# An attention and expert-layer kernel: regrouping the steps of the attention stage's beat

## What was changed

- The four score groups get a bank each, all in one order of the work: the scores are written together, and the transposes of a group go back into the bank that its scores came from. Buffers `mx`, `shifted` and `probT` go from two to four.
- The values of all four groups of a tile are multiplied together, one beat after its scores. The router and the ranks of the experts write to the bank of the values instead of that of the outputs.
- K's projection is TensorE's first work of a beat, V's follows the scores, one beat later than K's. The transposes of the normed x move into the beat that uses them.
- Steps M and R become one (M), with the second norm moved into V, so that the pipeline has one beat fewer. VectorE does the small operations of choice and slots in a row behind the four groups, and the last of them (the slots) at the head of the next beat, ahead of the maxima.
- GpSimd issues the first two scatters of a tile between the rotation of k and that of q, and the other two after the reciprocal deviations.
- The writes of the blank rows are spaced by three per beat instead of two, and their end is awaited at the head of beat 4's scatters.

The diff, cut to its core:

```diff
{CUT}
```

More of the change, by code:

```diff
@@ L301, in run @@
                 return step(i, p, half, on, base)
-            everything = set("LABVMRE")
+            everything = set("LABVME")
             for i in range(5):
@@ L313, in pipeline @@
             total = None if start is None else start + full * (TILES - 6)
-            for i in range(TILES - 1, TILES + 5):
+            for i in range(TILES - 1, TILES + 4):
                 n = run(i, i % 2, i // 2, stages(i), total)
@@ L457, in step @@
                     rotate(i, k_sb, k_cos, k_sin, k_rot, kparts_ready, k_ready)
+                if "E" in on:
+                    if isinstance(i, int) and i == 4:
+                        pool.wait_ge(blank_rows, 16 * 8)
+                    pool.wait_ge(rowvals_ready, i - 3)
+                    alone(pool)
+                    pool.wait_ge(slot_ready, i - 3)
+                    alone(pool)
+                    dispatch(p, range(2))
+                if "A" in on:
                     pool.wait_ge(q_in, i + 1)
@@ L509, in x_tile, with copy_rows @@
                 return x_all[:, bass.ds(i, 1), :].rearrange("p o d -> p (o d)")
+            def copy_rows(n, ks):
+                for k in ks:
+                    m = a.copy(rows[:, n, k, 0:DIM], xh2[:, n, :])
+                return m
             def step(i, p, half, on):
                 q = 1 - p
[L513 to L525, removed]
                 if "A" in on:
-                    act.wait_ge(kv_done, i + 1)
+                    act.wait_ge(k_done, i + 1)
                     reached(act, kparts_ready, i)
@@ L529, in step @@
                     a.copy(k_sb[:], ps_kv[:, 0:256]).then_inc(k_in, 1)
[L530 to L533, removed]
-                if "M" in on:
[L536 to L539, removed]
+                if "B" in on:
+                    act.wait_ge(v_done, 2 * i)
+                    if not isinstance(i, int) or i >= 3:
+                        act.wait_ge(av_done, 2 * (i - 2))
+                    for h in range(2):
+                        r = slice(h * SEQ, (h + 1) * SEQ)
+                        m = a.copy(v_pair[r, q, :, :, h, 0:HD],
+                                   ps_kv[r, 256:512].rearrange("p (b n d) -> p b n d", b=2, d=HD))
+                    m.then_inc(v_ready, 1)
@@ new lines, in step @@
+                if "L" in on:
+                    act.dma_start(ctxT[:, q, :], ctxT_d[:, bass.ds((i + 1) * P, P)]).then_inc(ctx_in[q], 16)
+                if "M" in on:
+                    if not isinstance(i, int) or i >= 5:
+                        act.wait_ge(scattered[q], 16 * TOPK * (half + (-2 if p == 0 else -1)))
+                    act.wait_ge(xh2_ready, i - 2)
+                    copy_rows(q, range(2))
+                if "A" in on:
+                    turned_x(i)
+                if "M" in on:
+                    act.wait_ge(x2T_done, i - 2)
+                    reached(act, router_done, i - 3)
+                    a.copy(xh2T[:].rearrange("p c t -> p (c t)"), ps_c[:, 0:256]).then_inc(xh2T_ready, 1)
@@ L540, in step @@
+                if "B" in on:
+                    exp_group(i - 1, 0)
+                    exp_group(i - 1, 1)
                 if "A" in on:
@@ L543, in step @@
                     a.copy(q_sb[:], ps_q[:, 256:512]).then_inc(q_in, 1)
+                    act.wait_ge(kT_done, i + 1)
+                    if not isinstance(i, int) or i >= 2:
+                        act.wait_ge(max_ready, GROUPS * (i - 1))
+                    kmask_part(i, p, range(0, 1))
+                if "V" in on:
+                    act.wait_ge(aT_done, i - 1)
+                    reached(act, wo_done, i - 2)
+                    a.copy(attnT[:].rearrange("p c t -> p (c t)"), ps_c[:, 0:256]).then_inc(attnT_ready, 1)
+                if "M" in on:
+                    reached(act, chosen_ready, i - 3)
+                    act.wait_ge(nmx_ready, i - 2)
+                    a.activation(expl[:], ps_o[:, ROUTER:ROUTER + EXPERTS], ACT.Exp, bias=nmx[:, 0:1],
+                                 accum_out=esum[:, 0:1]).then_inc(expl_ready, 1)
+                if "A" in on:
+                    kmask_part(i, p, range(1, 2))
+                if "B" in on:
+                    exp_group(i - 1, 2)
+                if "A" in on:
+                    kmask_part(i, p, range(2, HR)).then_inc(kmask_ready, 1)
+                if "B" in on:
+                    exp_group(i - 1, 3)
+                if "A" in on:
+                    act.wait_ge(qT_done, i + 1)
+                    a.copy(qT[:, p].rearrange("p c t -> p (c t)"), ps_q[:, 0:256]).then_inc(qT_ready, 1)
+                if "V" in on:
+                    act.wait_ge(shift_ready, i + 2)
+                    reached(act, rowvals_ready, i - 3)
+                    reached(act, x2T_done, i - 3)
+                    normed(xh2[:, p, :], x_tile(i + -2), 1).then_inc(xh2_ready, 1)
                 if "L" in on:
@@ L547, in step @@
                     normed(xhat[:], x_tile(i + 1), 0).then_inc(xhat_ready, 1)
-                if "B" in on:
-                    exp_group(i - 1, 0)
                 if "M" in on:
[L551 to L590, removed]
+                    copy_rows(q, range(2, TOPK)).then_inc(rowvals_ready, 1)
             act.wait_ge(shift_ready, 1)
@@ L735, in link @@
                     ch.sync()
-                B, V, M, R, L = (x in on for x in "BVMRL")
+                B, V, M, E, L = (x in on for x in "BVMEL")
                 q = 1 - p
[L739 to L747, removed]
@@ new lines, in step @@
+                if M:
+                    dve.wait_ge(expl_ready, i - 2)
+                    alone(dve)
+                    link(v.max(top8[:], expl[:]))
+                    alone(dve)
+                    ch.after(v.max_index(idx8[:], top8[:], expl[:]))
+                    ch.after(v.tensor_reduce(wsum[:], top8[:, 0:TOPK], AX.X, ALU.add))
+                    ch.sync()
+                    ch.after(v.tensor_copy(idxf[:], idx8[:, 0:TOPK]))
+                    ch.after(v.scalar_tensor_tensor(wclip[:], esum[:], 1e-12, wsum[:], ALU.mult, ALU.max))
+                    ch.sync()
+                    ch.after(v.reciprocal(rwsum[:], wclip[:]))
+                    with nc.allow_low_precision(reason="zeros and ones"):
+                        v.tensor_tensor(chosen[:], iota_e.unsqueeze(1).to_broadcast([P, TOPK, EXPERTS]),
+                                        idxf[:].unsqueeze(2).to_broadcast([P, TOPK, EXPERTS]), ALU.is_equal).then_inc(chosen_ready, 1)
@@ new lines, in step @@
+                if V:
+                    ch.after(v.bn_aggr(mv[:, 1], stats[:, 1]))
+                if L or V:
+                    ch.sync()
+                    v.tensor_scalar(var[:, both], mv[:, both, 1], EPS, None, ALU.add).then_inc(var_ready, 1)
+                if M:
+                    dve.wait_ge(rank_done, i - 2)
+                    ch.after(v.tensor_tensor(total[:], ps_o[:, RANK + EXPERTS:RANK + 2 * EXPERTS], over[:], ALU.add))
+                    v.tensor_tensor(place[:], ps_o[:, RANK:RANK + EXPERTS], over[:], ALU.add).then_inc(rank_read, 1)
+                    if not isinstance(i, int) or i >= 5:
+                        dve.wait_ge(scattered[q], 16 * TOPK * (half + (-2 if p == 0 else -1)))
@@ new lines, in values @@
+            def values(i, p):
+                pe.wait_ge(prob_ready, GROUPS * (i + 1))
+                pe.wait_ge(v_ready, i + 1)
+                reached(pe, attn_ready, i)
+                reached(pe, rank_read, i - 1)
+                for g in range(GROUPS):
+                    for j in range(PPG):
+                        pair = (j // 2) * (PAIRS // 2) + g * 2 + j % 2
+                        for b in range(2):
+                            q = slice(b * SEQ, (b + 1) * SEQ)
+                            m = mm(ps_o[q, pair * 18:(pair + 1) * 18], probT[:, g, j, q],
+                                   v_pair[:, p, b, pair].rearrange("p h d -> p (h d)"))
+                            if g == GROUPS - 1 and j == PPG - 1:
+                                m.then_inc(av_done, 1)
@@ L1048, in step @@
                 if "B" in on:
-                    values(i - 1, q, 1)
-                if "L" in on:
-                    turn_x(i + 1)
+                    turn(i - 1, 3)
+                if "M" in on:
+                    pe.wait_ge(chosen_ready, i - 2)
+                    for part_of, cols in ((tri, RANK), (ones_bf, RANK + EXPERTS)):
+                        for k in range(TOPK):
+                            m = mm(ps_o[:, cols:cols + EXPERTS], part_of[:], chosen[:, k, :], start=k == 0, stop=k == TOPK - 1)
+                    m.then_inc(rank_done, 1)
+                if "A" in on:
+                    pe.wait_ge(q_ready, i + 1)
+                    alone(pe)
+                    two_transposes(ps_q, q_rot).then_inc(qT_done, 1)
                 if isinstance(i, int) and i == 1:
```

287 lines of the change are left out of this document (109 added, 178 removed).

## The computation

```python
def xattn(x, ctx, pos, ctx_pos, Wq, Wkv, Wout, bout):
    q = (x @ Wq).reshape(b, n, 32, 8)
    k, v = jnp.split(ctx @ Wkv, 2, axis=-1)
    q, k = apply_axial_rope(q, pos), apply_axial_rope(k, ctx_pos)
    w = softmax(einsum('bqhd,bkhd->bhqk', q, k) / sqrt(8))
    return einsum('bhqk,bkhd->bqhd', w, v).reshape(b, n, 256) @ Wout + bout

x = x + xattn(layernorm(x), ctx, ...)
h = layernorm(x)
top_v, top_i = top_k(softmax(h @ gate_weight.T), 4)      # normalised over the four
x = x + sum over the four experts of  top_v * (silu(h @ gate.T) * (h @ up.T)) @ w2.T
```

## Baseline

| | |
|---|---|
| median of 3 runs | 520.97 us (517.11 to 529.04) |
| profiled execution, its own time | 520.49 us |
| its span | 518.3 us |
| PE, DVE, ACT, POOL busy | 385.3, 314.5, 260.9, 240.3 us |
| TensorE weight loads busy | 280.4 us |
| mean granted clock of TensorE | 0.908 |

### Profiler output for the unedited kernel

How to read it: one execution, slowest core, us unless ns; L and a number is a source line. 1 busy time by engine, 2 the same in 40 slices (tenths; PEclk the granted TensorE clock), 3 DMA queues, 4 the chain that set the end, 5 groups by cost and what they waited for, 6 DMA issues and landing times.

```text
span 518.3 us, 14215 instructions
## 1 busy us (share of the span) xinstructions
PE 385.3 (74%) x3904; PEld 280.4 (54%) x3904; DVE 314.5 (61%) x1102; ACT 260.9 (50%) x775; POOL 240.3 (46%) x318
## 2 busy tenths in 40 slices
PE   3799888888888888988521988788888878787300
PEld 2477666666666666666310655556666556565100
DVE  3265688888888788886671544445444444444087
ACT  4465664665656556662311555555555555555200
POOL 4433354666666546662452154444444444444400
PEclk9999998998999899996755899999999999999855
DMA  7999642344444111001113877768767666665299
GB/s 211 339 336 306 216 149 63 154 157 152 168 157 157 46 46 46 31 32 42 44 72 120 232 231 218 218 180 240 209 204 217 198 198 189 161 161 148 65 414 362
DMA packets 68141, 89.26 MB, mean 172 GB/s; under 512 B 10741, under 2 KB 60680, under 8 KB 67088
## 3 DMA queue, kind: packets, MB, share of 16 engines
q1 hardware_dynamic: 54944, 64.69, 41.5%
q0 software_dynamic: 7680, 16.93, 9.1%
q10 hardware_dynamic: 5488, 7.28, 3.9%
HBM read 57.07 MB, written 35.98 MB: 180 GB/s over the span
## 4 chain that ended last, share of the span: by engine, by line
PE 33%; issue 20%; DVE 16%; SPq 11%; POOL 5%; ACT 5%; DMA 4%; another core or an unknown queue 4%; ACTq 1%; DVEq 0%; POOLq 0%
PE bank L924 24%; SPq L377 6%; PE bank L928 5%; PE bank L956 3%; POOL rows_d L435 3%; DVE shared L722 2%; SPq L366 2%; POOL rstd L420 2%; DVE gu_sb L900 2%; SPq L283 1%; DMA gu_sb<-res_d 1%; PE bank L1077 1%; DMA shared<-rows_d 1%; DVE gu_sb L908 1%
## 5 line engine op out<-in xcount | busy, mean ns | idle before, releaser
L924 PE MATMUL bank<-shared 128*64 128x18 f32 (+2 forms) x2304 | 151.9, 297 | 3.3 <-DVE attn L808 0.7
L477 POOL DMA_INDIRECT res_d<-shared x96 | 94.6, 986 | 115.6 <-ACT shared L627 100.2
L924 PEld LDWEIGHTS bank<-shared 128*64 128x64 f32 (+1 forms) x2304 | 111.9, 139 | 32.6 <-issue 19.4
L435 POOL DMA_INDIRECT rows_d<-rows,slot_i x64 | 63.1, 985 | 70.0 <-DVE slot_i L856 55.1
L878 DVE SCALAR_TENSOR_TENSOR hid<-bank,shared,silu 128x96 f32<-128x96 f32 x96 | 30.5, 317 | 79.7 <-ACT silu L620 56.7
L928 PE MATMUL bank<-const,shared 128*128 128x128 f32 x288 | 54.2, 300 | 32.9 <-DMA shared<-rows_d 22.8
L613 ACT COPY shared<-gu_sb 128x384 f32 x96 | 48.5, 507 | 30.6 <-DMA ids<-rows_d 16.0
L716 DVE TENSOR_REDUCE mx<-bank 128x8 f32<-128x512 f32 x64 | 43.9, 686 | 32.7 <-PE bank L924 32.7
L928 PEld LDWEIGHTS bank<-const,shared 128*128 128x128 f32 x288 | 32.1, 147 | 55.4 <-issue 49.2
L866 DVE COPY shared<-bank 128x256 f32<-128x256 f32 x96 | 36.5, 420 | 36.7 <-PE bank L928 16.9
L924 PE MATMUL bank<-shared,hidT 96*64 96x256 f32 x384 | 51.4, 381 | 4.1 <-ACT hidT L608 4.1
(11 more groups left out here) (118 smaller groups left out, 580.4 us busy)
## 6 DMA issues: line engine op xcount, KB each, us to landing
shared<-in_w SPq DMA_DIRECT2D x192, 96.0 KB
rows_d<-blank SPq DMA_DIRECT2D x8, 1560.0 KB, 11.6
shared<-rows_d SPq DMA_DIRECT2D x48, 260.0 KB
gu_sb<-in_gu SPq DMA_DIRECT2D x8, 1536.0 KB
gu_sb<-res_d SPq DMA_DIRECT2D x8, 512.0 KB, 12.1
gu_sb<-res_d ACTq DMA_DIRECT2D x8, 512.0 KB, 12.3
out<-gu_sb ACTq DMA_DIRECT2D x8, 256.0 KB, 8.4
x_all<-in_x SPq DMA_DIRECT2D x1, 1792.0 KB, 10.0
```

The source lines that it names most:

```text
L435: g.indirect_dma_start(rows_d, bass.IndirectOffsetOnAxis(ap=slot_i[:, q, k:k + 1], axis=0), rows[:, q, k, :], None).then_inc(scattered[q], 16)
L477: g.indirect_dma_start(res_d, bass.IndirectOffsetOnAxis(ap=xb[:, u // 2, u % 2, COL_DEST:COL_DEST + 1].bitcast(I32), axis=0), yb[:, u % NB ...
L924: return t.matmul(out, lhsT, rhs, start=start, stop=stop)
```

## Expected

The prediction took engines waiting for each other to set the first stage's beat, with no engine full. From 521 us it took 10 us for shorter beats and 5 us for the drain: 506 us, range 496 to 518.

## Timing with the edit

New time over old: 1.0122, so slower.

The kernel after the change took 526.75 us (median of 10 runs, 523.81 to 530.16), the kernel before 521.16 us in the same comparison. The ratio is 1.0122, with a 95% interval of 1.0077 to 1.0166: the change makes the kernel 1.2% slower. The ratio compares only executions in the chip's faster state, so it differs a little from the quotient of the two medians. The forecast was 506 us.

What follows compares the result with a forecast made beforehand.

Steps and rivals of the forecast that it cites:

- The length of a beat before: First stage, steady beat of the kernel before: taken as 135.57 - 119.81 = 15.76 us, with no engine full in it.
- the forecast of 14.9 us for the new beat: First stage, steady beat after the change: 0.85 us less than before, over some 12 full beats, 10 us gained.
- The length of a beat after: First stage: second loop, VectorE's shift through ScalarE's norms and copies, then TensorE up to the ranks, summed to 15 us.
- The way to the other side: First stage: second loop over 16 us, k's copy behind norms or scatters holding row copies; about 522 us; no separate chance.
- VectorE's wait for the scores: First stage: 14.1 us over 135 us, 1.6 us a beat, most of it to go with a bank per group.
- the 1 us that the prediction set against the gain: VectorE, each beat: small operations in a row, each waiting for the one before, estimated to cost about 1 us.
- The prediction's other wait: ScalarE, first stage: 17.8 us over 135 us, 2.1 us a beat, said to be for the last group's transposes.
- One beat fewer: Drain of the first stage: loses a beat, slots 6.3 us apart, counted as 5 us saved because the merged step is longer.
- The second stage: The kernel's part after the first stage: predicted unchanged, with no gain or loss in the sum.

## Afterwards

### Why the prediction was wrong

**The main cause.** The change puts ScalarE's copy of k out of its bank, for which TensorE waits early in the beat before v's projection, behind two norms that wait for VectorE's shift. TensorE stands idle 2.4 us at the head of each beat (22.0 us in nine beats), and its granted clock falls behind that from 1.00 to 0.50 for 3.4 or 6.8 us in eight beats of nine. With the hole filled by unused transposes, all waits left as they are, the clock stayed at 1.00 over eight beats, a steady beat went from 15.37 to 14.64 us, and the kernel took 521.08 us instead of 526.75 us: the whole loss, back to the kernel before (a ratio of 0.9998 to it, 0.9960 to 1.0035). Moving k's copy ahead of the norms gave 522.0 us, moving the value matmuls into the hole 519.35 us. So the hole is the cause of the slowdown, and most of its price was the clock: filling it leaves the wait in place and still recovers the loss.

**The length of a beat before: the largest error of the sum.** The prediction took 15.76 us, the distance of one operation in two neighbouring beats of the trace. The mean over the eight steady beats from 102.72 to 220.41 us is 117.69 / 8 = 14.71 us. The beat taken as typical held a stretch of half clock, as these windows of the kernel before show; TensorE was idle just ahead of it (length, busy time of PE, PEld, DVE, ACT and POOL, then the clock, the DMA share and GB/s):

```profile
125.00:126.00 1.00, 0.04 (x2) 0.02 (x1) 1.00 (x5) 0.44 (x2) 0.07 (x1) 1.00 0.36 133
126.00:127.00 1.00, 1.00 (x3) 0.82 (x4) 1.00 (x8) 1.00 (x3) 0.00 (x0) 0.50 0.01 0
127.00:128.00 1.00, 1.00 (x4) 0.82 (x3) 0.84 (x4) 0.06 (x1) 0.00 (x0) 0.50 0.00 0
```

The next two beats were 14.2 and 14.3 us long (the same operation stands at 135.57, 149.75 and 164.03). Two of the eight steady beats held such a stretch and took 16.0 and 15.9 us; the other six had a mean of 14.29 us. Against 14.71 us, the forecast of 14.9 us for the new beat would have meant about 2 us lost over 12 beats, not 10 us gained. With that one number put right, the prediction's own sum comes to about 518 us.

**The length of a beat after: the loop was named rightly, the clock was left out.** The prediction named the loop from VectorE's shift over ScalarE's norms and k's copy to TensorE and back, and summed it to 15 us. At full clock it is shorter: 14.10 us in the one steady beat whose clock stayed up, and at most 14.64 us with the hole filled, where the extra work held v's projection back by another 0.3 to 0.6 us. The mean beat is 15.37 us because half-clock stretches came on top, and no term of the sum stood for them.

**The way to the other side that the prediction gave** was this loop with k's copy behind the norms, half a microsecond more per beat, and a time of 522 us. Its mechanism is the one that happened, without the clock, and the beats cost about what it says: 5.3 us over eight of them. (Its loop of over 16 us was counted from the beat of 15.76 us.) It was 5 us too low above all because it still counted on a drain 5 us shorter, where the end of the stage grew by 4.2 us. It was called the strongest rival, and yet its 522 us lay outside the stated range, which ended at 518 us. The prediction named another possible cause of it, scatters that hold the row copies. Two of ScalarE's four row copies did wait for scatters, 10.2 us in five beats, but these two stand behind k's copy in its list, so they did not make the hole; what their wait cost was not tested.

**VectorE's wait for the scores: right, and worth little.** The wait of 14.1 us in 135 us went. In the kernel after, VectorE waits elsewhere instead: 5.2 us for values, 6.1 us for the router, 4.0 us for its exponential. With the value matmuls moved into the hole and six unused transposes ahead of them, the clock was 0.98 and a beat 14.17 us, and of these waits only that for the exponential kept its size (3.6 us in eight beats). VectorE is busy 99.43 of 113.35 us there, 12.4 us a beat against 12.2 us before. So it idles 1.7 us a beat instead of 2.5; the 1 us that the prediction set against the gain, for small operations in a row, was not measured apart. The beat is 0.54 us shorter than the mean beat of before, and that kernel took 516.87 us, 0.8% less than before. Not all of this is the reordering: the seven beats of it whose clock stayed up have a mean of 14.10 us, against 14.29 us for the six such beats of the kernel before. The rest is that the clock falls less often. Which step bounds the beat at 14.17 us was not tested. The prediction's other wait, ScalarE's 17.8 us, is not for the last group's transposes: line 502 of the kernel before copies the transposes of the next tile's normed x. No term of the sum hung on it.

**One beat fewer: wrong.** The drain was to save 5 us. From the end of the eight steady beats to the load of the experts' numbers, which opens the second stage, it took 63.49 us instead of 59.25 us. The prediction read the drain's beat from the last two tiles' slots, 6.3 us apart; the step before that had taken 11.1 us (slots at 255.00 and 266.07). The last two are 10.1 us apart now:

```profile
269.03 0.17 DVE L755 CAST slot_i<-slot_k 128x4 int32<-128x4 f32 x1
...
279.12 0.17 DVE L755 CAST slot_i<-slot_k 128x4 int32<-128x4 f32 x1
```

The merged step holds the chain of two old ones: norm, transposes, router, choice, ranks, slots. While the pipeline drains nothing else covers it. In that chain ScalarE's row copies, which wait for an earlier tile's scatters to land, stand between the tile's norm and the copy that its router needs:

```profile
267.37 0.69 PE L923 MATMUL bank<-const,xh 128*128 128x128 f32 x2 [3.09 <-ACT xh L507]
...
270.19 0.71 ACT L514 COPY rows<-xh 128x256 f32<-128x256 f32 x2 [2.27 <-DMA rows_d<-rows,slot_i]
...
271.23 1.12 PE L919 MATMUL bank<-gate_sb,xh2T 128*128 128x64 f32 x4 [3.16 <-ACT xh2T L547]
```

That is read from the trace; no run moved it. What the runs do show is that the hole explains only a part: in the four kernels with the hole filled, used or taken away the same stretch took 60.4 to 61.7 us, still 1.1 to 2.4 us more than before. The end of the attention stage thus gave back 4.2 us, and its start, 2.7 us sooner, did not make up for it.

**The second stage: taken as unchanged, and it is not quite.** From the load of the experts' numbers to the end it took 238.6 us in the trace of before, and 240.5 to 243.1 us in the traces of all five kernels with the new order. Its code is the same, so something that the first stage leaves behind may make it longer; no run looked at it, and the cause is open.

### What to carry to other kernels

Take the length of a pipeline's beat as the mean over many beats, and look at the granted clock of the beats that you measure by: one beat can hold a clock stretch that its neighbours do not. When a change reorders the lists of several engines, follow each early need of the matmul engine back through the other engine's list, and ask which late result stands ahead of it there; a copy of 0.36 us behind the wrong wait cost more here than the banks per group had saved. An idle stretch of TensorE had a second price here, the clock after it, and filling it with work that nobody reads is a quick test of how large that price is; check in the trace that the filling is not longer than the wait.

### What the runs showed of the hardware

With a hole of about 2.4 us on TensorE in each beat the granted clock fell behind eight of nine holes. With no hole, but three gaps of 0.2 to 0.6 us inside the value matmuls of each beat, it fell in six of eight beats. In the kernel before, it fell behind an idle stretch of 0.96 us. The Trainium skill's page "TensorE: Matmul & The Clock Gate", section "Part 1: The HAM clock gate (the "warmup" mystery)", says that a hardware monitor sets the gate by how busy the engine has been recently, and that its two states pass half or all of the pulses. By that rule the filled hole should hold the clock, and the trace agrees: 1.00 over eight beats, against 0.85 with the hole.

Not expected was that a long run of small matmuls stops by itself. Directly behind the 32 matmuls of the scores, 29 of the 64 value matmuls ran and then came gaps of 0.26, 0.54 and 0.54 us with no semaphore behind them. Over eight steady beats such gaps came to 10.8 us, and with six transposes ahead of the values to 4.2 us. Behind the hole, or behind 12 transposes and v's projection, the same 64 ran in one piece. What the engine waits for in these gaps stays open.
